# A fused two-layer kernel: the first attention's scores two heads at a time on four row groups, three banks for each kind, and one bank for all turns

**Trace summary.** How to read it: one execution, slowest core, us unless ns; L and a number is a source line. 1 busy time by engine, 2 the same in 40 slices (tenths; PEclk the granted TensorE clock), 3 DMA queues, 4 the chain that set the end, 5 groups by cost and what they waited for, 6 DMA issues and landing times.

```text
span 828.3 us, 17060 instructions
## 1 busy us (share of the span) xinstructions
PE 702.0 (85%) x5377; PEld 477.7 (58%) x5408; DVE 537.7 (65%) x1278; ACT 488.8 (59%) x1052; POOL 281.4 (34%) x450
## 2 busy tenths in 40 slices
PE   6688988888898899891866899898889878999996
PEld 4354545555554554340765566565556567989895
DVE  3765777777777773048555978888888813653445
ACT  1245766766766674451014888899889966253431
POOL 1300032230413213120465677777777810000000
PEclk9666999999999995586886989999999998999999
DMA  7432112211211210000001210121012000000000
GB/s 283 137 101 59 42 45 56 52 42 41 62 40 43 60 44 2 0 1 0 1 10 42 51 40 21 46 51 38 23 41 51 2 1 1 8 8 13 6 7 14
DMA packets 17050, 32.81 MB, mean 40 GB/s; under 512 B 4498, under 2 KB 9787, under 8 KB 16484
## 3 DMA queue, kind: packets, MB, share of 16 engines
q1 hardware_dynamic: 16820, 28.95, 13.0%
q0 software_dynamic: 176, 3.17, 1.0%
HBM read 8.95 MB, written 1.07 MB: 12 GB/s over the span
## 4 chain that ended last, share of the span: by engine, by line
PE 61%; DVE 13%; ACT 12%; issue 9%; POOL 3%; DMA 1%; DVEq 1%; ACTq 1%; SPq 0%; POOLq 0%
PE bank L1269 11%; PE bank L1289 9%; PE bank L1585 8%; PE bank L1532 5%; PE bank L1460 4%; ACT prob L742 3%; PE bank L1471 3%; DVE negmax L905 2%; PE bank L1450 2%; PE bank L1297 2%; ACT hid L799 2%; PE bank L1373 2%; PE bank L1316 2%; DVE negmax L1097 2%; PE bank L1305 2%
## 5 line engine op out<-in xcount | busy, mean ns | idle before, releaser
L905 DVE TENSOR_REDUCE negmax<-bank 128x2 f32<-128x512 f32 x256 | 170.8, 688 | 78.6 <-PE bank L1269 75.4
L631 ACT ACTIVATE probs<-bank 128x512 f32<-128x512 f32 x256 | 149.4, 601 | 105.8 <-PE bank L1273 105.4
L579 POOL TENSOR_TENSOR dec<-clip,w_late 128x512 f32<-128x512 f32 x128 | 138.9, 1091 | 50.3 <-DVE clip L1090 45.2
L1269 PE MATMUL bank<-stack 32*128 32x256 f32 x512 | 123.5, 351 | 25.1 <-DVE negmax L905 15.1
L1273 PE MATMUL bank<-stack 32*128 32x256 f32 x512 | 124.6, 352 | 3.4 <-ACT probs L631 3.4
L742 ACT ACTIVATE prob<-dec,negmax 128x256 f32<-128x256 f32 x256 | 116.6, 510 | 17.3 <-DVE negmax L1097 15.9
L1269 PEld LDWEIGHTS bank<-stack 32*128 32x128 f32 x512 | 75.7, 201 | 87.3 <-DVE negmax L905 44.1
L1090 DVE TENSOR_SCALAR clip<-bank 128x512 f32<-128x512 f32 x128 | 87.1, 681 | 31.1 <-PE bank L1450 29.4
L1460 PE MATMUL bank<-w_early,prob 128*128 128x128 f32 x512 | 86.9, 294 | 15.3 <-ACT prob L742 14.9
L799 ACT ACTIVATE hid<-bank,w_late 128x256 f32<-128x256 f32 x144 | 57.3, 473 | 70.1 <-PE bank L1532 70.0
L1097 DVE TENSOR_REDUCE negmax<-dec 128x2 f32<-128x512 f32 x128 | 86.2, 674 | 0.0
(11 more groups left out here) (227 smaller groups left out, 959.4 us busy)
## 6 DMA issues: line engine op xcount, KB each, us to landing
stack<-hl SPq DMA_DIRECT2D x96, 128.0 KB
stack<-hl SPq DMA_DIRECT2D x128, 64.0 KB, 2.1
w_late<-in_late SPq DMA_DIRECT2D x1, 3379.0 KB, 14.6
tabs<-table_rows POOLq DMA_DIRECT2D x1, 3072.0 KB, 11.4
w_early<-in_early SPq DMA_DIRECT2D x1, 1160.0 KB, 5.3
x_all<-in_x SPq DMA_DIRECT2D x1, 1024.0 KB, 7.3
out<-x_all SPq DMA_DIRECT2D x8, 128.0 KB, 1.9
stack<-zeros SPq DMA_DIRECT2D x32, 16.0 KB
```

The source lines that it names most:

```text
L579: gp.tensor_tensor(dec[:, u % 4, :], clip[:, u % 2, :], wl("decay"), ALU.mult).then_inc(c_mul, 1)
L631: nc.scalar.activation(probs[:, r % 2, j, :], ps_b[j % 2][:, :], ACT.Exp, scale=SCALE0).then_inc(s_exp, 1)
L905: nc.vector.tensor_reduce(negmax[:, u // 2, u % 2, :, j], ps_a[j % 2][:, :].rearrange("p (t k) -> p t k", t=NT), AX.X, ALU.max, negate=Tru ...
L1269: ins_a = mm(ps_a[j % 2][:, t * T:(t + 1) * T], stack[rows_a, g, 0, w, t * 128:(t + 1) * 128], stack[rows_a, g, 1, w, :], start=True, stop ...
```

**Old kernel.**

- median of 3 runs: 836.27 us (825.56 to 841.68)
- the profiled execution, its span: 830.06 us, 828.3 us
- mean granted TensorE clock: 0.908
- TensorE busy: 702.0 us (85%)
- VectorE busy: 537.7 us (65%)
- ScalarE busy: 488.8 us (59%)
- GpSimd busy: 281.4 us (34%)
- chain that ended last: PE 61%, DVE 13%, ACT 12%, issue 9%

**Computes.**

```python
mod = (silu(c) @ wmod)                      # shifts, scales and gates by batch
h = layernorm(x) * (1 + ca) + sa
w1 = softmax(einsum('bhtd,bhsd->bhts', q1, k1) * hs**-0.5)
w2 = softmax(einsum('bhtd,bhsd->bhts', q2, k2) * hs**-0.5)
out = einsum('bhts,bhsd->bhtd', w1 - lamb * w2, v)
x = x + ga * (1.0 - lamb) * (layernorm(out) * ln_gamma + ln_beta)
# then a routed feed-forward (top-k over tokens), a second attention
# with a decay, and a routed feed-forward with two of eight experts
```

**Patch.**

- Scores: 16 steps of two heads per batch in place of 32 of one. A step fills two heads of kind A and two of kind B, on four row groups, with three banks for each kind.
- One bank (`ps_o`) for probabilities times v, one (`ps_x`) for all turns and projections. Probabilities times v of a round are split over two steps.
- The maxima of four heads are turned in one transpose of 32 columns in place of four of 8.
- `stack` has 5 slots in place of 4. q and k are copied raw from the bank by ScalarE and split by GpSimd, into a doubled `hl`.
- Warm matmuls (bf16, on a constant tile): 256 columns in each step, 512 where a step has one kind only (three times for A alone), and 56 of 512 columns ahead of the wait for the top-k.
- The chain that computes the gate rows is spread over the first batch of VectorE; its three copies go to ScalarE; `spreading` is moved behind the routing.
- The loop over batches 3 to 6 is written out.

```diff
+SET_STEPS = 17
+WARM = 256
+SLOTS = 5
+TOPK_WARM = 56
...
+        ps_s, ps_t, ps_o, ps_x = banks[0:3], banks[3:6], banks[6], banks[7]
...
-            with eng.Fori(1 + past, B - 1) as b:
-                body(b)
-            for b in range(B - 1, B + past):
+            for b in range(1 + past, B + past):
...
+            def split(b, part):    # GpSimd
...
+                gp.tensor_copy(flat(hi), raw[:, part, :]).then_inc(high, 1)
+                gp.wait_ge(high, b + 1)
+                gp.tensor_tensor(flat(lo), raw[:, part, :], flat(hi).bitcast(F32), ALU.subtract).then_inc(low, 1)
...
-                nc.scalar.activation(probs[:, r % 2, j, :], ps_b[j % 2][:, :], ACT.Exp,
+                nc.scalar.activation(probs[:, r % 2, j, :], ps_t[n % 3][:, :], ACT.Exp,
...
-                        ps_a[j % 2][:, :].rearrange("p (t k) -> p t k", t=NT), AX.X, ALU.max,
+                        ps_s[n % 3][:, :].rearrange("p (t k) -> p t k", t=NT), AX.X, ALU.max,
...
+            def fill(b, p):
+                bb, off, m = b_step(b, p)
+                two_a, two_b = has(b, 0), has(b, off)
+                h, n, ka = 2 * p, 32 * b + 2 * p, 4 * b + p // 4
+                mm_, kb = 32 * bb + m, 4 * bb + m // 8
+                if two_a:
+                    if p % 4 == 0:
+                        pe.wait_ge(s_st[ka % SLOTS], loaded(ka))
                     ge(pe, s_a_max, n - 1)
+                if two_b:
+                    if m % 8 == 0:
+                        pe.wait_ge(s_mrow[kb % SLOTS], 16 * (kb // SLOTS + 1))
+                    ge(pe, s_exp, mm_ - 1)
+                if two_a and two_b:
+                    keep_warm(ps_s[n % 3], WARM)
+                elif two_a:
+                    for _ in range(3):
+                        keep_warm(ps_s[n % 3], 512)
+                elif two_b:
+                    keep_warm(ps_t[mm_ % 3], 512)
                 for t in range(NT):
+                    for i in range(2):
+                        if two_a:
+                            rows = slice(32 * ((h + i) % 4), 32 * ((h + i) % 4) + 32)
+                            ins = mm(ps_s[(n + i) % 3][:, half_a], stack[rows, ka % SLOTS, 0, w, tok],
+                                     stack[rows, ka % SLOTS, 1, w, :], start=True, stop=True)
...
+                        if two_b:
+                            rows = slice(32 * ((m + i) % 4), 32 * ((m + i) % 4) + 32)
+                            ins = mm(ps_t[(mm_ + i) % 3][:, half_a], stack[rows, kb % SLOTS, 1, w, tok],
+                                     stack[rows, kb % SLOTS, 0, w, :], start=True, stop=True)
...
             def turn_max(b, g, it):
...
-                for x_ in range(2 * NT):
-                    ins = nc.tensor.transpose(ps_m[0][0:8, x_ * 128:(x_ + 1) * 128],
-                                              mhl[:, g, x_, :, :].rearrange("p j s -> p (j s)").bitcast(F32), ident)
+                nc.tensor.transpose(ps_x[0:32, 0:128], mhl[:, g, :, :, :].rearrange("p j s x -> p (j s x)").bitcast(F32),
+                                    ident).then_inc(s_mtr, 1)
...
+                for p in range(16):
+                    fill(b, p)
+                    if p in (0, 4, 8, 12) and has(b, -1):
+                        turn_pv(b - 1, p // 4, b)
...
+                    pb, poff, pr, half_t = pv_step(b, p)
+                    if has(b, poff):
+                        pv(pb, pr, half_t)
...
             def before_first():
                 warm_up(ps_b[1], 5)
-                pe.wait_ge(s_set, 20)
-                pe.wait_ge(s_gs, 1)
+                pe.wait_ge(s_rowc, 3)
+                pe.wait_ge(s_dum, 1)
...
             ins.then_inc(s_rt, 1)
+            for _ in range(TOPK_WARM):
+                keep_warm(ps_m[0], 512)
             pe.wait_ge(s_ge, 16)
```

More of the change, by code:

```diff
@@ L179, in build @@
         s_mcp = sem("max_turned_copied")
-        s_st = [sem(f"stack_loaded{g}") for g in range(G)]
-        s_mrow = [sem(f"max_rows_loaded{g}") for g in range(G)]
+        s_st = [sem(f"stack_loaded{g}") for g in range(SLOTS)]
+        s_mrow = [sem(f"max_rows_loaded{g}") for g in range(SLOTS)]
+        s_qc, s_kc = sem("q_copied"), sem("k_copied")
         s_ln = [[sem(f"ln{i}_{n}") for n in ("stats", "meanvar", "eps", "rstd", "normal")] for i in range(3)]
@@ L356, in ge, with b_step, pv_step, loaded @@
                 eng.wait_ge(s, value)
[L359 to L365, removed]
+        def b_step(b, p):
+            m = 2 * p - B_LAG
+            return (b - 1, -1, m + 32) if m < 0 else (b, 0, m)
+        def pv_step(b, p):
+            r, t = (p - 11) // 2, (p - 11) % 2
+            return (b - 1, -1, r + 8, t) if r < 0 else (b, 0, r, t)
+        def loaded(k):
+            return 64 * (k // SLOTS + 1) + 16
         held = [0]
@@ L390, in _ @@
             sp.dma_start(rb2_s[:, :], rb2).then_inc(s_small, 16)
-            sp.wait_ge(s_const, 4)
-            for g in range(G):
+            sp.wait_ge(s_const, 5)
+            for g in range(SLOTS):
                 sp.dma_start(stack[3::16, g, 1, :, :].bitcast(F32),
@@ L401, in load_stack @@
                     sp.wait_ge(s_qlo, b + 1)
-                ge(sp, s_b_full, 32 * b - 24 + 8 * g)
+                ge(sp, s_b_full, 8 * (k - SLOTS) + 8)
                 rows_g = slice(32 * g, 32 * g + 32)
[L404 to L407, removed]
+                h, dst = hl[rows_g, b % 2], stack[:, k % SLOTS]
+                for part, src in ((0, h[:, 2:0:-1]), (1, h[:, 2:4]), (2, h[:, 0:2])):
+                    sp.dma_start(dst[part::4].bitcast(F32), src.bitcast(F32)).then_inc(s_st[k % SLOTS], 16)
+                sp.dma_start(dst[3::16, 0].bitcast(F32),
+                             zeros[:, :].rearrange("p (w t) -> p w t", w=2)).then_inc(s_st[k % SLOTS], 16)
             def load_max(b, g):
-                sp.wait_ge(s_mcp, 4 * b + g + 1)
-                sp.dma_start(stack[3::16, g, 0, :, :].bitcast(F32),
-                             mrow[:, g, :].rearrange("p (w t) -> p w t", w=2).bitcast(F32)).then_inc(s_mrow[g], 16)
+                k = 4 * b + g
+                sp.wait_ge(s_mcp, k + 1)
+                sp.dma_start(stack[3::16, k % SLOTS, 0, :, :].rearrange("p w (x t) -> p (w x) t", x=NT).bitcast(F32),
+                             mrow[:, g, :].bitcast(F32)).then_inc(s_mrow[k % SLOTS], 16)
             def body(b):
+                if has(b, 0):
+                    load_stack(b, 2)
                 if has(b, -1):
@@ L487, in spread_v @@
                 gp.tensor_copy(v32[:, :, hh, 0:HS], vs[:, :, hh, :]).then_inc(s_vc, 1)
+            def split(b, part):
+                hi, lo = ((2, 0), (1, 3))[part]
+                copied, high, low = ((s_qc, s_qhi, s_qlo), (s_kc, s_khi, s_klo))[part]
+                gp.wait_ge(copied, b + 1)
+                if b >= 2:
+                    for g in range(G):
+                        k = 4 * (b - 2) + g
+                        gp.wait_ge(s_st[k % SLOTS], loaded(k))
+                flat = lambda i: hl[:, b % 2, i, :, :].rearrange("p w t -> p (w t)")
+                gp.tensor_copy(flat(hi), raw[:, part, :]).then_inc(high, 1)
+                gp.wait_ge(high, b + 1)
+                gp.tensor_tensor(flat(lo), raw[:, part, :], flat(hi).bitcast(F32), ALU.subtract).then_inc(low, 1)
             def body(b):
@@ L495, in body @@
                     inverse_std(2, b - 2)
+                if has(b, 1):
+                    split(b + 1, 0)
                 if has(b, 0):
                     spread_v(b, 1)
+                if has(b, 1):
+                    split(b + 1, 1)
                 if has(b, -1):
@@ L541, in _ @@
             gp.wait_ge(s_xin, 16)
-            run_loop(gp, body, rows_in, past=2, first=rows_out)
+            run_loop(gp, body, rows_in, past=2)
             def experts0(b, i, last=False):
@@ new lines, in copy_max, with copy_raw @@
+                k = 4 * b + g
+                act.wait_ge(s_mtr, k + 1)
+                if k >= 4:
+                    act.wait_ge(s_mrow[(k - 4) % SLOTS], 16 * ((k - 4) // SLOTS + 1))
+                nc.scalar.activation(mrow[:, g, :], ps_x[0:32, 0:128], ACT.Copy).then_inc(s_mcp, 1)
+            def copy_raw(b, part):
+                act.wait_ge([s_q, s_k][part], b + 1)
+                ge(act, [s_qlo, s_klo][part], b)
+                nc.scalar.activation(raw[:, part, :], ps_x[:, :], ACT.Copy).then_inc([s_qc, s_kc][part], 1)
@@ new lines, in body @@
+            def body(b):
+                for p in range(16):
+                    bb, off, m = b_step(b, p)
+                    if has(b, off):
+                        exp_fill(bb, m)
+                        exp_fill(bb, m + 1)
+                    if p in (0, 4, 8, 12) and has(b, -1):
+                        copy_turned(b - 1, p // 4)
+                    if p == 1 and has(b, -1):
+                        copy_max(b - 1, 3)
+                    if p in (5, 9, 13) and has(b, 0):
+                        copy_max(b, p // 4 - 1)
+                    if p == 2 and has(b, 0):
```

(150 more changed lines are left out.)

195 lines of the change are left out of this document (52 added, 143 removed).

**Outcome.** New time over old: 0.935, so faster.

The changed kernel takes 775.97 us (774.12 to 780.54, 4 runs) against 833.51 us (825.56 to 841.68): a ratio of 0.935, 95% interval 0.925 to 0.944. That is 57.5 us less, inside the predicted range and 14 us under the predicted 790 us. The ratio leaves out one slow execution of the kernel before (841.68 us). The profiled execution took 774.12 us, its span is 772.5 us, its mean granted clock 0.942 (before 0.908).

The account below looks back on a forecast made before the run. No engine was taken as saturated: TensorE nearly full, the rest hand-over. Steady batches 31 us, gate steps 6, first batch and drain 6, top-k 3: 836 less 46 is 790 us, 8 in 10 between 768 and 815 us.

Parts of the forecast that it names:

- TensorE stops being the bound: Steady batch of the first attention: TensorE's busy time falls from 31.4 us to some 24 us.
- The fills: Score matmuls on TensorE, per batch: 32 fills, 16 us, become 16 fills of 0.5 us, 8 us less.
- The transposes of the maxima: TensorE, per batch: one transpose in place of four takes off about 0.4 us four times, 1.6 us.
- the added warm matmuls: TensorE, per batch of the first attention: they cost about 1.5 us.
- 31.5 us per batch: Steady batch of the first attention: 36 us falls to 31.5 us, 4.5 us in each of seven periods, 31 us.
- the hand-over: Rest of a steady batch's period: VectorE waiting for score matmuls, TensorE for an emptied bank; no size given.
- the one bank for turns: Steady batch: a single bank for turns adds waits for ScalarE's copies; no separate size given.
- 6 us of gate steps off the path to the first fill: Start of the kernel: chained gate steps leave the path to the first score matmuls, about 6 us less.
- 6 us at the first batch and the drain: Ends of the first attention, where the clock is low: denser fills and warm matmuls gain some 6 us.
- 3 us from the warm matmuls ahead of the top-k: Ahead of the top-k: warm matmuls there give perhaps 3 us.
- The way to the other side: First attention: less busy TensorE lowers the clock, a batch takes about 41 us, the kernel 870 us; slower given 0.05.

**Why the prediction was right in direction and range, and which term was off.**

The prediction was 790 us, 46 us less, with 31 us in steady batches, 6 at the start, 6 at the first batch and the drain, and 3 ahead of the top-k. The measured loss is 57.5 us on medians, 55.9 us between the profiled executions (830.06 and 774.12 us). Of the 14 us by which the forecast time is off, 3 are the kernel before, 836 us in the forecast and 833.5 us here. Of the 55.9 us, 1.8 lie ahead of the first maximum, 44.0 between the first and the last maximum, 9.9 in the drain, and almost none behind it. The 44.0 us are 1.1 in the first two batches, 34.2 in the next five and 8.7 in the last. So the total was near because terms that were put too low and terms that did not come made up for each other in part, and that part was luck.

- *Main cause, shown.* The steady batch of the first attention fell from 35.5 to 29.2 us at full clock, mostly because VectorE waits less for TensorE (8.5 us idle per batch before, 3.8 after). Two parts of the change are both needed. With the third PSUM bank of each kind taken out of use, a batch took 34.4 us and the kernel 833 us, all of the kernel's gain gone, though the busy times of TensorE, VectorE and ScalarE in that batch stayed within 0.5 us. With the two heads of a step kept apart by a warm matmul, so that two row groups work at once in place of four, TensorE was busy all of a batch of 33.1 us and the kernel took 813.5 us. The rest of the change has a share that these do not show: the low parts moved to GpSimd took most of 1.6 us off VectorE's busy time per batch, which wasn't tried alone, and one transpose of the maxima in place of four, put into the kernel before, took 1.3 us off a batch at full clock.
- *TensorE stops being the bound: right in direction, too large in size.* It was put at some 24 us per batch and measured at 27.0 us of 29.2. The fills were forecast to lose 8 us, from 16 to 8: the 8 was right (8.1 us), but the fills of the kernel before took 14.7 us, so the loss is 6.6 us. The transposes of the maxima lost 1.3 us (forecast 1.6). A term that was put at nothing is the product of probabilities and v, which the change splits over two steps: eight matmuls take 0.64 us where sixteen took 1.07 us, so it grew from 8.6 to 10.2 us per batch. The forecast of 1.5 us for the added warm matmuls is near: sixteen of 0.28 us (4.4 us of busy time) stand in place of eight of 0.38 us (3.0 us).
- *31.5 us per batch: the term that was mis-sized.* The gain was put at 4.5 us in each of seven periods. Measured, it is 6.3 us at full clock, and 7.2 us on average over the six periods between copies of v (36.5 to 29.3 us), as some of the earlier batches had run at a clock of 0.82 to 0.95. The prediction did not give the hand-over a size: VectorE's wait for TensorE fell from 0.25 to 0.11 us for each maximum, 4.5 us over the 32 maxima of a batch. It charged the one bank for turns with waits for ScalarE's copies; those that the trace shows are about 1 us per batch. All 256 maxima took 245.7 us in place of 289.7, and 42.9 of the 44 us saved lie behind the first two batches, where 31 were forecast for the steady ones.
- *6 us of gate steps off the path to the first fill: wrong.* They left the path, but the first maximum starts only 1.8 us earlier (31.0 to 29.2 us). Behind them stood the loads of q and k, which now go through a copy by ScalarE and 1.9 us of splitting on GpSimd.
- *6 us at the first batch and the drain: too low, and not in the parts that were named.* Measured, the first two batches and the drain gained 11 us. From its first maximum to that of the second batch, the first batch grew from 36.1 to 38.1 us; the warm matmuls cost more than that, as without them it took 32.1 us. The second fell from 39.1 to 36.0 us, 7 us above a steady one: TensorE sits idle in it for 5.2 us, from 67.8 to 73 us, until the maxima of the first batch are loaded into `stack`. That load of 16 KB took 9.6 us, where the other 31 of its kind took 1.7 to 2.9 us, and it overlaps the 3 MB load of `tabs`, which the change moved to this place. With the warm matmuls left out of the first attention the same load, again beside that of `tabs`, took 9.2 us. A kernel with `tabs` loaded elsewhere wasn't tried. The drain gained 9.9 us (28.3 to 18.4 us), at a clock of 1.00 in place of 0.56. The warm matmuls were not what gained it: without them it took 16.1 us. With the third bank out of use it took 24.0 us.
- *3 us from the warm matmuls ahead of the top-k: wrong.* From the first hidden matmul to the first matmul after the top-k took 44.6 us before and 44.9 us after; VectorE's selection sets that time, as TensorE waits 5.4 us for it behind the last warm matmul.
- *The way to the other side, a low clock for whole batches:* it did not happen in the changed kernel (1.00 in all windows from 80 to 300 us). It did in the kernel before with the one transpose alone: batches of 41.6 and 44.3 us at 0.79 and 0.69, and runs of 843 to 868 us. So the risk was real in size (870 us had been named), and that it did not come in the changed kernel was not to be read from the rows.
- *Left on the table.* Without its warm matmuls in the first attention the changed kernel took 752.6 us, with the clock still at 1.00 in the steady batches. There VectorE is busy 25.4 of 27.15 us and is the bound. The Trainium skill, TensorEngine Tiling (Array Packing), PSUM Bottleneck, warns that after row tiling the emptying of PSUM may be what bounds; this trace agrees, with 32 maxima of 0.68 us each, 21.9 us of the batch, that VectorE reads from PSUM.

**What to carry to other kernels.**

When no engine is saturated, count the hand-over: with two results per step, a third bank per kind lets TensorE fill while VectorE still reads. The whole change without it gave nothing here (833 us), or, with the warm matmuls gone as well, 2.3% in place of 9.6%. Price both together: the third bank without four row groups, with a warm matmul between the heads, gave 2.2% in place of 6.5%. A warm matmul that stands between "bank empty" and the next fill is on the critical path (29.2 against 27.15 us per batch here): check the granted clock without it before keeping it. When a large load is moved, look at what small loads go out beside it. And take a group's price from the rows: splitting a run of sixteen matmuls into two of eight cost 1.6 us per batch here.

**What the runs showed of the hardware that was not expected.**

- Taking warm matmuls away did not lower the granted clock: 1.00 in steady batches with TensorE busy 23.8 of 27 us, and in the drain 1.00 with 15.7 of 18 us. The kernel before had 0.56 in its drain with 22.9 of 28.3 us busy.
- A small cut of TensorE's work (one transpose for four) came with a clock of 0.69 to 0.80 over four batches, and its shortest run was 12.9 us over the profiled one of the kernel before, while a batch at full clock was 1.3 us faster. Busy share alone doesn't tell the two: TensorE was busy 30.6 of 34.2 us just before.
- With two banks in place of three the granted clock was lower in the same batches: 0.73 to 0.95 without warm matmuls, where three banks had 1.00 in the steady ones. What in the order of work lowers it wasn't tried.
- A 16 KB load that otherwise lands in 1.7 to 2.9 us took 9.6 us while a 3 MB load was under way.
